# Gate and up products of routed tiles in split fp32r instead of float32

**Profile.** How to read it: one execution, slowest core, us unless ns; L and a number is a source line. 1 busy time by engine, 2 the same in 40 slices (tenths; PEclk the granted TensorE clock), 3 DMA queues, 4 the chain that set the end, 5 groups by cost and what they waited for, 6 DMA issues and landing times.

```text
span 695.4 us, 12634 instructions
## 1 busy us (share of the span) xinstructions
PE 645.0 (93%) x3918; PEld 517.1 (74%) x3918; DVE 404.3 (58%) x1178; ACT 321.2 (46%) x728; POOL 237.4 (34%) x343
## 2 busy tenths in 40 slices
PE   3798899999999999999999798999999999999992
PEld 2597798888988889889888686757675666666661
DVE  6635666666666666666666686968773443222221
ACT  3413655655556555555564542557676231222220
POOL 4520717144171441714416419104400022233321
PEclk9799999999999999999999999599999999999997
DMA  8403941001010010100000005998981022433321
GB/s 279 136 1 121 292 172 46 16 16 46 0 45 15 15 45 0 47 13 0 16 0 8 1 16 96 273 223 254 273 211 32 15 46 43 72 54 50 50 32 23
DMA packets 34177, 53.81 MB, mean 77 GB/s; under 512 B 6144, under 2 KB 22944, under 8 KB 32600
## 3 DMA queue, kind: packets, MB, share of 16 engines
q1 hardware_dynamic: 27240, 37.92, 19.3%
q0 software_dynamic: 5744, 6.98, 6.5%
q10 hardware_dynamic: 1152, 8.39, 3.7%
HBM read 37.51 MB, written 13.67 MB: 74 GB/s over the span
## 4 chain that ended last, share of the span: by engine, by line
PE 72%; SPq 6%; DVE 5%; DMA 3%; issue 2%; ACT 1%; POOL 0%; DVEq 0%; ACTq 0%; POOLq 0%
PE bank L34 14%; PE bank L36 13%; PE bank L35 13%; PE bank L1236 11%; PE bank L1256 5%; PE bank L243 5%; PE bank L1179 2%; PE bank L1131 2%; SPq L525 2%; DMA k_rows<-alibi_rows 2%; PE bank L1165 2%; SPq L540 2%; PE bank L1247 1%; DVE v_rows_lo L2005 1%; PE bank L1149 1%
## 5 line engine op out<-in xcount | busy, mean ns | idle before, releaser
L297 POOL TENSOR_SCALAR probs<-probs,recip 128x512 f32<-128x512 f32 (+3 forms) x128 | 65.9, 535 | 187.0 <-DVE recip L281 187.0
L1236 PE MATMUL bank<-w_gate_up,tile_T 128*128 x184 | 86.9, 594 | 1.2 <-ACT tile_T L1344 1.2
L260 ACT ACTIVATE probs<-bank,neg_max 128x512 f32<-128x512 f32 (+3 forms) x128 | 66.3, 525 | 40.7 <-DVE neg_max L275 38.0
L1101 POOL DMA_INDIRECT out_x<-expert_out,expert_out_id x23 | 35.9, 1560 | 134.9 <-DVE expert_out L1570 95.9
L275 DVE CUSTOM_DVE_ANT_0 bank<-bank,mask_row 128x512 f32<-128x512 f32 (+3 forms) x128 | 60.6, 516 | 21.8 <-PE bank L36 19.4
L1407 DVE CUSTOM_DVE_ANT_0 bank<-bank,mask_row 128x512 f32<-128x512 f32 (+3 forms) x128 | 59.1, 523 | 15.4 <-PE bank L1131 14.9
L434 DVE SCALAR_TENSOR_TENSOR qk_T_lo<-bank,biases,qk_T_hi 128x512 fp32r<-128x512 f32 x64 | 47.5, 748 | 34.8 <-ACT qk_T_hi L431 34.7
L267 ACT ACTIVATE probs_T_hi<-bank 128x512 fp32r<-128x512 f32 (+1 forms) x96 | 47.0, 529 | 41.5 <-PE bank L243 41.5
L287 DVE TENSOR_TENSOR probs_T_lo<-bank,probs_T_hi 128x512 fp32r<-128x512 f32 (+1 forms) x96 | 54.4, 595 | 13.0 <-ACT probs_T_hi L267 13.0
L431 ACT ACTIVATE qk_T_hi<-bank,biases 128x512 fp32r<-128x512 f32 x64 | 44.1, 690 | 35.5 <-PE bank L36 31.1
L34 PE MATMUL bank<-xnorm_T_hi,qk_w_hi 128*128 128x512 f32 x128 | 55.8, 436 | 1.4 <-DVE xnorm_T_lo L171 1.4
(11 more groups left out here) (296 smaller groups left out, 1656.6 us busy)
## 6 DMA issues: line engine op xcount, KB each, us to landing
w_gate_up<-in_w_gate_up ACTq DMA_DIRECT2D x8, 1024.0 KB
qk_raw<-in_w_qk SPq DMA_DIRECT2D x16, 256.0 KB, 2.7
w_down<-in_w_down SPq DMA_DIRECT2D x4, 1024.0 KB, 15.4
q_rows<-head_rows SPq DMA_DIRECT2D x48, 64.0 KB
k_rows<-head_rows SPq DMA_DIRECT2D x48, 64.0 KB
moe_rows<-blank SPq DMA_DIRECT2D x1, 2967.0 KB, 13.1
tile_rows<-moe_rows SPq DMA_DIRECT2D x23, 129.0 KB, 2.1
v_raw<-in_w_v SPq DMA_DIRECT2D x8, 256.0 KB, 2.6
```

The source lines that it names most:

```text
L260: act.activation(self.probs[u % 2][:, P_AT[q]:P_AT[q] + (q + 1) * P], SCORE_BANK[q], ACT.Exp, bias=self.neg_max[:, u % 2, q:q + 1], scale= ...
L297: pool.tensor_scalar(row, row, self.recip[:, u % 2, q:q + 1], 1.0, ALU.mult, ALU.mult)\
L1236: mm = pe.matmul(GU_BANKS[k % 2][h][:, :], x_T[k % 2][:, c, :], w1_all[:, bass.ds(e, 1), c, h * INNER:(h + 1) * INNER] .rearrange("p o n - ...
```

**Starting point.**

| What | Value |
|---|---|
| time, median of three runs | 697.99 us (692.92 to 700.48) |
| profiled execution, its time and span | 697.22 us, 695.4 us |
| mean granted TensorE clock | 0.971 of full |
| busy over the span: PE, DVE, ACT, POOL | 93%, 58%, 46%, 34% |
| busy between 630 and 655 us: PE, DVE, ACT, POOL | 25.00, 7.08, 6.29, 8.31 us |
| chain of waits at a tile: one half of gate and up, down | 1.72, 1.73 us |
| start of gate and up, half 0, in two tiles running | 633.92, 639.74 us |
| DMA that ends the chain, issue to landing | 3.96 us |

**Task.**

```python
xn = _layernorm(x)
# attention of layer 1
return out @ Wo + bo
# experts of layer 1
router_logits = xn @ gate_weight.T          # 8 experts
probs = softmax(router_logits)
top_v, top_i = top_k(probs, 2)
top_v = top_v / top_v.sum(-1)
for gu, dp, w in experts:                   # gu: 1024 x 256, dp: 256 x 512
    gate, up = split(xn @ gu.T, 2)
    hidden = silu(gate) * up
    acc = acc + w[:, None] * (hidden @ dp.T)
# result
x + attention + acc
```

**Change tried.** From the third tile on, x is split in high (ScalarE, out of the transposed bank) and low (VectorE), and the gate and up weights of the tile's expert are split in four parts of 128x512: high by a ScalarE copy, low by a VectorE subtraction. There is one buffer for each part, and it is written again for each tile, once the product of the tile before has read it. The products run as `mm3`. The first two tiles stay as they were. Besides, the bias of the attention's output is no longer added to the rows by GpSimd (eight operations) but with the four sums on VectorE; the router product of batch row 0 comes ahead of the first scores; the routing steps on VectorE come one unit later.

```diff
-            for t in range(NT):
-                pool.tensor_tensor(xs[:, t, :], xs[:, t, :], out_bias[:, 1, :], ALU.add).then_inc(biased1, 1)
...
-                    sp.wait_ge(biased1, 2 * n + 2)
+                    sp.wait_ge(rows1_done, 2 * n + 2)
...
+                    if k > WHOLE_TILES:
+                        pe.wait_ge(x_low, k - WHOLE_TILES)
                     for c in range(DC):
                         mm = pe.transpose(X_BANK[:, c * P:(c + 1) * P], tiles_x[k % 4][:, c * P:(c + 1) * P], ident[:, :])
...
-                    for c in range(DC):
-                        mm = pe.matmul(GU_BANKS[k % 2][h][:, :], x_T[k % 2][:, c, :],
-                                       w1_all[:, bass.ds(e, 1), c, h * INNER:(h + 1) * INNER]
-                                       .rearrange("p o n -> p (o n)"), start=c == 0, stop=c == DC - 1)
+                    if k < WHOLE_TILES:
...
+                    else:
+                        if h == 0:
+                            pe.wait_ge(x_low, k - WHOLE_TILES + 1)
+                        for c in range(DC):
+                            j = h * DC + c
+                            pe.wait_ge(w1_low, part_no(k, j))
+                            mm = mm3(pe, GU_BANKS[k % 2][h][:, :], (x_T[k % 2][:, c, :], x_lo[k % 2][:, c, :]),
+                                     (w1_hi[j][:, :], w1_lo[j][:, :]), c == 0, c == DC - 1)
...
+                route_product(0)
                 pe.wait_ge(rows_set, 3)
                 pe.wait_ge(ring1_free, QK_USES[1][-1] + 1)
                 scores(0)
                 first_v()
                 scores(1)
-                route_products()
+                route_product(1)
...
+                def w1_round(k, j, e):
+                    if k > WHOLE_TILES:
+                        act.wait_ge(gu_ready, 2 * (k - 1) + j // DC + 1)
+                    act.activation(w1_hi[j][:, :], w1_part(e, j), ACT.Copy).then_inc(w1_high, 1)
...
                     if k + 2 < TILES:
                         move_x(k + 2)
+                        e = act.value_load(tile_e[0:1, k + 2:k + 3], min_val=0, max_val=E1 - 1)
                     if k + 1 < TILES:
                         gate(k + 1)
+                    if k + 2 < TILES:
+                        w1_round(k + 2, 0, e)
                     tail(k, 0)
                     move_h(k)
                     tail(k, 1)
+                    if k + 2 < TILES:
+                        for j in range(1, PARTS):
+                            w1_round(k + 2, j, e)
                     tail(k, 2)
...
-                        route(u - 1)
+                        route(u - 2)
...
-                    dve.tensor_copy(xs[:, 2 * n:2 * n + 2, :], TAIL_BANK[:, :].rearrange("p (t d) -> p t d", d=D))\
-                       .then_inc(out_added, 1)
+                    dve.tensor_tensor(xs[:, 2 * n:2 * n + 2, :], TAIL_BANK[:, :].rearrange("p (t d) -> p t d", d=D),
+                                      last_bias[:, :].rearrange("p (o d) -> p o d", o=1).to_broadcast([P, 2, D]),
+                                      ALU.add).then_inc(out_added, 1)
...
+                def w1_rest(k, j, e):
+                    dve.wait_ge(w1_high, part_no(k, j))
+                    dve.tensor_tensor(w1_lo[j][:, :], w1_part(e, j), w1_hi[j][:, :].bitcast(F32), ALU.subtract)\
+                       .then_inc(w1_low, 1)
...
+                    m = k + WHOLE_TILES
+                    if m < TILES:
+                        x_rest(m)
+                        e_of[m] = dve.value_load(tile_e[0:1, m:m + 1], min_val=0, max_val=E1 - 1)
+                    if WHOLE_TILES < m <= TILES:
+                        w1_rest(m - 1, PARTS - 1, e_of[m - 1])
                     tail(k, 0)
                     move_h(k)
+                    if m < TILES:
+                        w1_rest(m, 0, e_of[m])
                     if k + 1 < TILES:
                         gated(k + 1)
                     tail(k, 1)
+                    if m < TILES:
+                        for j in range(1, PARTS - 1):
+                            w1_rest(m, j, e_of[m])
                     move_y(k)
                     tail(k, 2)
```

More of the change, by code:

```diff
@@ L105, in build @@
     ones = sbuf(whole, "ones", [P, P])
-    zeros_bf = sbuf(whole, "zeros_bf", [P, 512], BF16)
+    last_bias = sbuf(whole, "last_bias", [P, D])
     ident_bf = sbuf(whole, "ident_bf", [P, P], BF16)
@@ L454, in build @@
     qk1 = [place(f"qk1_{x}", [P, 2, DC, T], F32R) for x in ("hi", "lo")]
+    v1_at = at_offset[0]
     v1 = place("v1", [P, NT, NH1 * VS + VW - VS])
@@ L484, in build @@
     o_kept = [None, place("pv_rows1", [P, PAIRS1 // 2 - 1, S]), None]
+    probs_at.append(at_offset[0])
     probs_T.append(place("probs1_T4", [P, SCORES]))
@@ L493, in build @@
     o_kept[0] = place("pv_rows0", [P, PAIRS1 // 2, S])
+    y_id = place("expert_out_id", [P, TILES], I32)
+    WHOLE_TILES = 2
+    assert at_offset[0] <= tok_at - 4 * NT * (NH1 * VS + VW - VS)
     at_offset[0] = tok_at
@@ L544, in all_stored @@
     def all_stored(eng):
-        eng.wait_ge(biased1, NT)
+        eng.wait_ge(rows1_done, NT)
         for m in range(DC):
@@ L554, in build @@
     lg_T = raw[0:E1, 0, :]
-    biased1 = sem("biased1")
     routed_T = sem("routed_T")
@@ L633, in build @@
         sums_done = sem("sums_done")
-        spread_out = sem("gates_by_row")
         rank_step = sem("rank_step")
-        ranked = sem("ranked")
         gate_step = sem("gate_step")
         sr_done = sem("sr_done")
-        norms_done = sem("norms_done")
+        gate_products = sem("gate_products")
         gate_act = sem("gate_act")
-        r_turned = sem("r_turned")
         r_sp_done = sem("r_sp_done")
-        r_col_done = sem("r_col_done")
         spread_done = sem("spread_done")
@@ L688, in _ @@
                 pool.memset(ones[:, :], 1.0).then_inc(consts_done, 1)
-                pool.memset(zeros_bf[:, :], 0.0).then_inc(consts_done, 1)
                 pool.memset(c_hi[:, :].bitcast(F32), 0.0).then_inc(consts_done, 1)
@@ L744, in _ @@
                     act.wait_ge(comb, b + 1)
-                    act.wait_ge(consts_done, 4)
+                    act.wait_ge(consts_done, 3)
                     act.activation(c_hi[b * H0:(b + 1) * H0, b * S:(b + 1) * S], banks[b][b * H0:(b + 1) * H0, :],
@@ L776, in _ @@
                 link(dve.reciprocal(g[:, 6, :], g[:, 5, :]))
-                dve.wait_ge(norms_done, 1)
+                dve.wait_ge(gate_products, 1)
                 nrm = banks[5]
@@ L792, in _ @@
                 each = banks[4][0:B * E0, 0:E0]
-                dve.wait_ge(spread_out, 1)
+                dve.wait_ge(gate_products, 2)
                 dve.wait_ge(loaded_sel, 96)
@@ L808, in _ @@
                 low(1)
-                dve.wait_ge(ranked, 1)
+                dve.wait_ge(gate_products, 3)
                 link(dve.tensor_scalar(g[:, 12, :], banks[4][0:B, 2 * E0:3 * E0], E0 / 2, gs[:, 3:4],
@@ L823, in _ @@
                                               ALU.mult, ALU.mult))
-                dve.wait_ge(r_turned, 1)
+                dve.wait_ge(gate_products, 4)
                 dve.tensor_copy(r_T[:, :], banks[4][0:E0, 0:B]).then_inc(r_sp_done, 1)
@@ L831, in _ @@
                                   ALU.mult).then_inc(r_sp_done, 1)
-                dve.wait_ge(r_col_done, 1)
+                dve.wait_ge(gate_products, 5)
                 dve.tensor_copy(r_col[:, :, :], banks[5][:, 0:EH * B].rearrange("p (t b) -> p t b", b=B))\
@@ L874, in _ @@
                 pe.wait_ge(loaded_ident, 16)
-                pe.wait_ge(consts_done, 2)
+                pe.wait_ge(consts_done, 1)
                 ln_pe(pe)
@@ L889, in _ @@
                                    start=(c == 0), stop=(c == DC - 1))
-                mm.then_inc(norms_done, 1)
+                mm.then_inc(gate_products, 1)
                 project(1)
@@ L893, in _ @@
                 pe.wait_ge(loaded_sel, 96)
-                pe.matmul(banks[4][0:B * E0, 0:E0], gate_sel[:, :], g[:, 8, :], start=True, stop=True).then_inc(spread_out, 1)
+                pe.matmul(banks[4][0:B * E0, 0:E0], gate_sel[:, :], g[:, 8, :], start=True, stop=True).then_inc(gate_products, 1)
                 project(2)
                 pe.wait_ge(rank_step, 6)
-                pe.matmul(banks[4][0:B, 2 * E0:3 * E0], back_sel, ranks[:, 3, :], start=True, stop=True).then_inc(ranked, 1)
+                pe.matmul(banks[4][0:B, 2 * E0:3 * E0], back_sel, ranks[:, 3, :], start=True, stop=True).then_inc(gate_products, 1)
                 for n in (3, 4):
@@ L900, in _ @@
                 pe.wait_ge(gate_step, 17)
-                pe.transpose(banks[4][0:E0, 0:B], g[:, 15, :], ident[0:B, 0:B]).then_inc(r_turned, 1)
+                pe.transpose(banks[4][0:E0, 0:B], g[:, 15, :], ident[0:B, 0:B]).then_inc(gate_products, 1)
                 project(5)
@@ L904, in _ @@
                 pe.matmul(banks[5][:, 0:EH * B], sel_half[:, :], r_spread[:, :, :].rearrange("e t b -> e (t b)"),
```

(102 more changed lines are left out.)

**Predicted.** TensorE was taken to limit the routed tiles, and GpSimd's serial scatter-adds the end. Gains of 3.4 us, about 1 us and perhaps 1 us were summed as 5 us, giving 693 us, range 685 to 702.

**Effect.** Change in run time: +0.91%.

| | before | after |
|---|---|---|
| time, median (range, runs) | 696.29 us (691.41 to 704.33, 20) | 702.32 us (697.90 to 710.15, 20) |
| ratio after to before, 95% interval | | 1.0091 (1.0064 to 1.0119) |
| profiled execution, time and span | 697.22 us, 695.4 us | 698.40 us, 696.6 us |
| mean granted TensorE clock | 0.971 | 0.953 |
| busy over the span: PE, DVE, ACT, POOL | 93%, 58%, 46%, 34% | 91%, 66%, 52%, 34% |

The change makes the kernel 0.9% slower. The traces show where time moved, the medians how much; what a typical execution after the change loses beyond these 1.2 us is not in the trace.

What follows compares the result with a forecast made beforehand.

Steps and rivals of the forecast that it cites:

- its three terms, 3.4, 1 and 1 us: Last four scatter-add steps 3.4 us, earlier chain start about 1 us, idle time filled ahead of second attention perhaps 1 us.
- the steps of the chain of scatter-adds: Scatter-adds on GpSimd, each waiting for the one before: 18 steps from 579.88 to 664.17 us, 4.68 us each.
- about 1 us earlier, from the filled idle time: Start of the scatter-add chain: earlier by what tiles 2 to 4 save, about 1 us; filled idle time was a separate term.
- The router product and the removed GpSimd bias additions fill idle time: Ahead of the second attention: moved router product and removed GpSimd bias additions fill idle time, giving perhaps 1 us.
- Three fp32r passes save 0.17 us a product, 0.68 a tile: Gate and up on TensorE: 0.69 us a product instead of 0.86, 14 us over 21 tiles.
- the 0.5: Routed tiles: waits eat some of the 0.68 us gain, leaving about 0.5 us a tile.
- VectorE in strict order: Tiles: VectorE paces them at 6.3 us, 0.5 us longer over 21 tiles, giving 708 us; slower by over 1%: 0.15.
- forecast 4.9: Tiles: VectorE's busy time rises from 1.65 to about 4.9 us of a 5.1 us tile.
- The chain of scatter-adds sets the end: End of the kernel: set by GpSimd's scatter-adds, each waiting for the one before, with a backlog from the four residual sums.
- the last four steps win 3.4 us: End of the scatter-add chain: last four steps take 18.7 us at 4.68 each instead of 22.1, winning 3.4 us.

**Why the prediction was wrong.**

The forecast was 693 us, a gain of 5 us (its three terms, 3.4, 1 and 1 us, add to 5.4) with most of the chance within 1%; the kernel takes 702.32 us against 696.29.

**The main cause.** The work taken out of the way ahead of the tiles brings TensorE to unit 8 of the second attention, whose rows are loaded back from HBM, before the loads have landed. It waits 2.23 us there instead of 0.84, its granted clock falls to half, and for about 14 us it works at 1.2 GHz. With 16 throw-away products put into that wait the clock stayed at full level and the ratio to the kernel before went from 1.0091 to 0.9995 (0.9953 to 1.0036), with the scatter-adds starting 6.1 us earlier. With the parts ahead of the tiles alone the ratio was 1.0072 (0.9998 to 1.0146), with the split alone 0.9984 (0.9945 to 1.0022). The Trainium skill, "TensorE: Matmul & The Clock Gate", section "HAM oscillation", says that a wait for a DMA between two groups of matmuls can take the clock back to half, so that the next group starts cold; the traces of all these kernels agree, with full clock after a wait of 0.84 us and half clock after waits of 2.23, 2.3, 2.7, 3.8, 4.48 and 4.6 us.

**Why no gain is left.** That accounts for the loss, not for the missing gain, for which a second step failed: the steps of the chain of scatter-adds, whose length the forecast took as unchanged, became longer, from 4.68 to 4.91 us. Between the two profiled executions the first scatter-add starts 3.0 us later (forecast: about 1 us earlier, from the filled idle time), the chain reaches tile 4 in 2.3 us less, its next 18 steps take 4.2 us more, and the last four 3.8 us less. That is 1.1 of the 1.2 us by which the two spans differ. The medians differ by 6.0 us; the rest is in neither trace and stays open.

Step by step:

- *"The router product and the removed GpSimd bias additions fill idle time ahead of the second attention and give perhaps 1 us."* This step failed. The idle time was filled (between 420 and 440 us TensorE stands idle for 0.75 us, where it was 3.09) and TensorE did gain 3.6 us by unit 7, but the next thing it needed was set by the loads, which came only 2.2 us earlier. The lead became a longer wait, and the wait cost the clock: the units from there to 473.41 us took 16.75 us where they had taken 11.11, 0.3 us of it for counts that moved there. The forecast counted filled idle time as gain without asking what ends the next wait.
- *Three fp32r passes save 0.17 us a product, 0.68 a tile; about 0.5 after waits.* The mechanism held, and the 0.5 was a little low: a tile went from 5.82 to 5.17 us, 0.65 saved. VectorE in strict order, the rival that would have made the tile 6.3 us, did not come true: its subtraction took 686 ns, it was busy some 4.5 us of a tile (forecast 4.9), and TensorE stayed fully busy.
- *The chain of scatter-adds sets the end, and hides most of that gain.* This held: TensorE finished at 673.4 us and the span ended at 696.6. With the four sums left out of the chain the ratio fell to 0.9858 (0.9781 to 0.9935).
- *At 4.68 us a step the last four steps win 3.4 us, and the chain starts about 1 us earlier.* From the first scatter-add the chain reached tile 4 in 28.37 us instead of 30.63, so 2.3 us were won there, and the last four steps won 3.8 us. This step failed in between: the 18 steps from tile 4 on were assumed to keep their 4.68 us and took 4.91, 88.44 us instead of 84.29, a loss of 4.2. Of the 6.0 us won ahead of and behind these steps 1.9 are left, which lies within the interval of the split alone, 0.9984 (0.9945 to 1.0022). The longer steps come with the split: in all five traces that have it and keep the sums in the chain these 18 steps took 88.4 to 89.2 us, in the two with float32 tiles 84.3 and 85.2 us. Of the added 4.2 us the DMA operation on GpSimd accounts for some 1.8; the rest, with one step of 6.37 us and the slower steps of the sums in it, is not explained.

**What to carry to other kernels.**

Before idle time of the engine that sets the pace is counted as a gain, look for the next thing it waits for: if a load sets that date, the gain turns into waiting, and on TensorE a wait of 2.23 us at this place cost another 5 us or so through the clock. When a serial chain of DMAs ends the kernel, work out its steps times their count first; a faster product ahead of it is worth only what the chain can take up. Where such a wait can't be removed, harmless products in it can be cheaper than the idle time.

**What the runs showed of the hardware that was not expected.**

Half clock followed a wait of 2.23 us, and it lasted about 14 us (to about 471 us) with TensorE busy 15.34 of the 16 us from 456 to 472; being busy did not bring it back at once. The length of a wait alone does not decide: ahead of the second tile TensorE waits 1.20 and then 0.48 us in the kernel after and keeps full clock, while with both router products put back behind the second scores the same two waits are followed by some 4 us of half clock (the product behind them, in the kernel after, then in that run):

```profile
543.67 1.98 PE L1270 MATMUL bank<-w_gate_up,tile_T 128*128 x4 [0.48 <-ACT tile_T_hi L1387]
```

```profile
544.58 3.34 PE L1270 MATMUL bank<-w_gate_up,tile_T 128*128 x4 [0.48 <-ACT tile_T_hi L1387]
```

VectorE and GpSimd held each other up here in some operations, when both worked on SBUF. While GpSimd added the bias in the kernel before, two operations on 4 columns took 0.72 and 0.65 us; without it, in the kernel after, 0.17 us each (timelines of GpSimd and VectorE before, then of VectorE after):

```profile
431.66 5.53 POOL L1744 TENSOR_TENSOR x_rows<-x_rows,out_bias 128x256 f32<-128x256 f32 x8
```

```profile
435.81 0.72 DVE L1417 CAST max_columns<-neg_max 128x4 fp32r<-128x4 f32 x1
436.57 0.65 DVE L1419 TENSOR_TENSOR max_columns<-neg_max,max_columns 128x4 fp32r<-128x4 f32 x1
```

```profile
433.60 0.17 DVE L1473 CAST max_columns<-neg_max 128x4 fp32r<-128x4 f32 x1
433.80 0.17 DVE L1475 TENSOR_TENSOR max_columns<-neg_max,max_columns 128x4 fp32r<-128x4 f32 x1
```

The other way round, GpSimd's scatter-add operation took longer when VectorE had begun to subtract weights just before (both inputs of the subtraction lie in SBUF). In the kernel after, all five operations of 1.85 to 2.03 us began 0.07 to 0.26 us behind the start of such a subtraction; one that began 0.06 us ahead of a subtraction took the usual 1.54 us (timelines of VectorE and GpSimd around both):

```profile
619.78 0.69 DVE L1649 TENSOR_TENSOR w_gate_up_lo<-w_gate_up,w_gate_up_hi 128x512 fp32r<-128x512 f32 x1 [0.33 <-issue]
...
640.46 0.69 DVE L1649 TENSOR_TENSOR w_gate_up_lo<-w_gate_up,w_gate_up_hi 128x512 fp32r<-128x512 f32 x1 [0.33 <-issue]
```

```profile
619.85 2.03 POOL L1132 DMA_INDIRECT out_x<-expert_out,expert_out_id  x1 [3.13 <-DVE expert_out L1628]
...
640.40 1.54 POOL L1132 DMA_INDIRECT out_x<-expert_out,expert_out_id  x1 [3.00 <-DVE expert_out L1628]
```

With the four sums left out of the chain, where nearly every scatter-add waits for VectorE's result, 14 of 23 began 0.06 to 0.24 us behind the start of a subtraction and took 1.87 to 2.05 us, hence the mean of 1827 ns. The Trainium skill, "SBUF — State Buffer", section "Who interferes with whom", says that a VectorE instruction with two SBUF inputs contends with a GpSimd instruction that reads SBUF; the traces agree in kind, with these numbers. That this port is what lengthened the operations is argued from it; no run took the overlap away with all else kept.
